# When the attention's first layer-norm statistics and normalisation run within a pass

**Profiler page.** How to read it: one execution, slowest core, us unless ns; L and a number is a source line. 1 busy time by engine, 2 the same in 40 slices (tenths; PEclk the granted TensorE clock), 3 DMA queues, 4 the chain that set the end, 5 groups by cost and what they waited for, 6 DMA issues and landing times.

```text
span 3893.0 us, 68598 instructions
## 1 busy us (share of the span) xinstructions
PE 3175.9 (82%) x17390; PEld 2022.7 (52%) x17390; DVE 2985.2 (77%) x5234; ACT 2417.3 (62%) x5390; POOL 2913.4 (75%) x3055
## 2 busy tenths in 40 slices
PE   5687888778889888988889888988889888777782
PEld 3233354335556555655556555655556555556672
DVE  2698989988898888888888888888898888822110
ACT  2454576456757766676756767676757767665451
POOL 1465667685769897888968897888968887976755
PEclk8788898789989998999989999999989998987996
DMA  3965656465869677886869677886869677856783
GB/s 83 221 148 136 151 131 163 121 160 138 223 172 256 162 206 197 229 216 160 232 178 249 167 203 201 229 218 161 228 186 252 165 196 204 234 157 181 236 243 109
DMA packets 420320, 730.00 MB, mean 188 GB/s; under 512 B 56203, under 2 KB 313814, under 8 KB 417750
## 3 DMA queue, kind: packets, MB, share of 16 engines
q1 hardware_dynamic: 302422, 484.13, 49.9%
q10 hardware_dynamic: 99072, 203.47, 17.1%
q0 software_dynamic: 18432, 37.93, 3.6%
HBM read 596.93 MB, written 100.07 MB: 179 GB/s over the span
## 4 chain that ended last, share of the span: by engine, by line
PE 25%; POOL 23%; issue 21%; DVE 15%; ACT 9%; DMA 3%; ACTq 2%; SPq 1%; POOLq 1%; DVEq 0%; PEldq 0%
POOL prod L698 11%; DVE state L1584 6%; PE ps_conv L901 6%; PE ps_main L967 5%; DVE ps_x L1571 3%; PE ps_g L1085 2%; POOL got L821 2%; POOL rows_in L798 2%; POOL hidden L810 2%; PE ps_g L1092 2%; PE ps_y L981 2%; PE ps_h L1073 2%; PE ps_x L915 2%; DMA dt_rep<-dt_dram 1%; ACT g_sb L1392 1%
## 5 line engine op out<-in xcount | busy, mean ns | idle before, releaser
L698 POOL TENSOR_TENSOR prod<-state,c_rep 128x384 f32<-128x384 f32 x1536 | 1534.4, 1008 | 587.3 <-DVE state L1584 569.3
L1584 DVE TENSOR_TENSOR_SCAN state<-dt_rep,carry,ps_x 128x384 f32<-128x384 f32 x1280 | 1285.1, 1004 | 0.0
L1571 DVE TENSOR_TENSOR ps_x<-ps_x,db_rep 128x384 f32<-128x384 f32 x1536 | 852.7, 555 | 243.0 <-PE ps_x L915 230.3
L1208 ACT ACTIVATE dt_rep<-dt_rep,vecs 128x768 f32<-128x768 f32 x768 | 718.3, 936 | 144.0 <-DMA dt_rep<-dt_dram 100.0
L915 PE MATMUL ps_x<-x_stack,copy 96*128 96x384 bf16 x1536 | 534.9, 350 | 304.1 <-DVE state L1584 300.7
L901 PE MATMUL ps_conv<-gx,w_conv 128*128 128x384 f32 x1728 | 690.6, 507 | 7.8 <-DVE parts L1601 4.6
L915 PEld LDWEIGHTS ps_x<-x_stack,copy 96*128 96x128 bf16 x1536 | 154.0, 100 | 680.5 <-DVE state L1584 491.4
L1392 ACT ACTIVATE g_sb<-ps_g,w_down 128x128 f32<-128x128 f32 x1032 | 305.0, 371 | 263.6 <-PE ps_g L1092 257.1
L901 PEld LDWEIGHTS ps_conv<-gx,w_conv 128*128 128x128 f32 x1728 | 302.1, 195 | 218.6 <-issue 131.8
L1073 PE MATMUL ps_h<-u_t,w_up 128*128 128x128 f32 x2064 | 329.0, 299 | 101.4 <-DVE silu L1801 77.8
L810 POOL TENSOR_TENSOR hidden<-g_sb,silu 128x384 f32<-128x384 f32 x344 | 344.4, 1001 | 81.2 <-ACT u_out L1398 72.1
(11 more groups left out here) (256 smaller groups left out, 4960.1 us busy)
## 6 DMA issues: line engine op xcount, KB each, us to landing
dt_rep<-dt_dram SPq DMA_DIRECT2D x384, 768.0 KB
w_up<-in_w_exp ACTq DMA_DIRECT2D x344, 384.0 KB, 5.1
w_down<-in_w_exp ACTq DMA_DIRECT2D x344, 193.5 KB
x_stack<-parts SPq DMA_DIRECT2D x576, 48.0 KB
u_in<-rows_in SPq DMA_DIRECT2D x344, 64.5 KB
rows_out<-u_out SPq DMA_DIRECT2D x344, 64.0 KB
dt_dram<-dt SPq DMA_DIRECT2D x192, 96.0 KB
qv<-in_x SPq DMA_DIRECT2D x48, 192.0 KB
```

The lines of the kernel that those rows point to most:

```text
L698: pool.tensor_tensor(prod[:, k % HS, :], state[:, k % HS, :], c_rep[:, c % 2, :], ALU.mult).then_inc(s_prod.sem, 1)
L1208: act.activation(dt_rep[:, g % XS, q:q + 2, :], dt_rep[:, g % XS, q:q + 2, :], ACT.Exp, scale=decay_rate).then_inc(s_decay.sem, 2)
L1571: dve.tensor_tensor(x_n, x_n, db_rep[:, c % 2, :], ALU.mult).then_inc(s_inflow.sem, 1)
L1584: dve.tensor_tensor_scan(state[:, k % HS, :], dt_rep[:, g % XS, q, :], ps_x[k % XB][:, 0:T], init, ALU.mult, ALU.add).then_inc(s_state.sem, 1)
```

**Old kernel.**

- median of 3 runs: 3892.0 us (3887.76 to 3893.32)
- the profiled execution: time, span: 3894.85 us, 3893.0 us
- mean granted TensorE clock: 0.906
- busy: TensorE, VectorE, GpSimd, ScalarE: 82%, 77%, 75%, 62%
- chain that ended last: TensorE, GpSimd, issue, VectorE, ScalarE: 25%, 23%, 21%, 15%, 9%
- product on GpSimd (line 698), 1536 times: 1008 ns each
- ScalarE waits for GpSimd's variance (line 728): 49.8 us in 22 waits
- VectorE's L1593 waits for ScalarE's copy of the convolution (line 1248): 69.9 us in 35 waits

**Computes.**

```python
x = x + conv_ref(_gn(x), ...)          # 8 images of 48 x 48 tokens, 128 channels; a scan over the 2304 tokens
t = _to_tokens(x)
t = t + attn_ref(_ln_t(t), ...)        # linear attention
t = t + ffn_ref(_ln_t(t), ...)         # 8 experts, the best 2 of each token

def attn_ref(x, norm_gamma, w_qkv, w_out, out_gamma):
    x = layer_norm(x, norm_gamma)
    qkv = jnp.einsum('bnc,fc->bnf', x, w_qkv)
    ...
```

**Change tried.** The first row statistics begin at step 27 instead of 24, so that GpSimd's parts are at steps 27, 29 and 31 and ScalarE's roots at 28 and 30. The six normalisations are at steps 31 to 36 instead of 30 to 35. The reload of `t1` (step 26) and the transposes (from step 32) stay.

```diff
-T_STAT, T_BACK, T_NORM = 24, 26, 30
+T_STAT, T_BACK, T_NORM = 27, 26, 31
```

**Forecast.** ScalarE was taken to set the pace early in each pass; 28 us saved would give 3864 us, but with most given back, 0.4 us a pass (3 us) was net: 3889 us, range 3866 to 3904.

**Outcome.** New time over old: 1.0053, so slower.

The changed kernel took 3908.46 us (median of 6 runs, 3902.99 to 3923.07), the kernel before 3889.88 us beside it (6 runs, 3885.46 to 3893.32): a ratio of 1.0053 over the runs, 95% interval 1.0034 to 1.0072 (the two medians alone give 1.0048). The change made the kernel slower by about half a per cent.

The account below looks back on a forecast made before the run.

Parts of the forecast that it names:

- Two of three table loads go, and VectorE's wait of 3.56 us with them: Early in each pass: ScalarE saves 2.57 us of table loads, VectorE's 3.56 us wait vanishes; 28 us over eight images.
- The gain is given back within ten steps: After the convolution's copy: most of the gain is lost within ten steps, leaving 0.4 us a pass, 3 us.
- GpSimd works without a pause, so the normalisation begins 1.6 us later: GpSimd's offsets come behind three more 1.0 us products, less a 1.35 us wait; first normalisation begins about 1.6 us later.
- The copy for the key projection lands within 1 us of where it was: ScalarE's copy of the first normalised chunk, needed by TensorE, lands between 1 us earlier and 1 us later.
- One normalisation fewer stands ahead of that copy: ScalarE's queue ahead of the key projection's copy: one normalisation fewer, 1.26 us, and one decay fewer.
- The strongest slower way: 1.5 us a pass at the first transpose, 3904 us: TensorE, in order, stands at the first transpose; each pass loses 1.5 us, 12 us in all, giving 3904 us.

**Why the prediction was wrong.**

The prediction was 3889 us with a range of 3866 to 3904 and put most of the chance on no change or faster; the kernel became 0.53% slower (ratio 1.0053, 1.0034 to 1.0072), outside the range.

The main cause, as the runs showed it: each pass first gains 2.8 us and is then 2.5 us late at step 40, because the first normalisation's offsets come too late from GpSimd, and with them ScalarE's copy of the first transposed chunk, which TensorE's key projection needs. With the offsets computed one step earlier, and all else as in the change, the kernel took 3895.45 us against 3895.72 for the kernel before beside it (ratio 1.0004, 0.9994 to 1.0015).

- *Two of three table loads go, and VectorE's wait of 3.56 us with them.* Right for the loads, of which the run has 14 fewer, and the wait is gone in the seven passes with an attention. But 3.56 us was its size in the last four of them; in the first three it was 1.1, 2.7 and 1.4 us. By step 30 a pass is 2.8 us ahead in the mean, which is 20 us in seven passes and not the 28 us of eight times 3.56. The Trainium skill, page "ScalarE: Activation LUTs", section "What ACT_TABLE_LOAD costs", gives 1283 ns for the load and 1380 ns for a drain with it. The trace agrees with the load (1.28 us) and not with the drain here: in the kernel before, a load begins at 2612.52 and the next operation at 2613.82, 1.30 us later, and the operation ahead of it had ended at 2612.50.
- *The gain is given back within ten steps.* Right in direction, and too small: a swing of 3.2 us a pass was reckoned with, which left 0.4 us, and from step 30 to step 40 it is 5.3 us, from 2.8 us ahead to 2.5 us late.
- *GpSimd works without a pause, so the normalisation begins 1.6 us later.* This term was mis-sized. In that pass it began 2.39 us later, counted from the end of the scan of step 24, and 2.5 us later in the mean of passes 1 to 7 (15.6 against 13.2 us behind that scan). The wait for the variance moved to a place ahead of the second copy of the convolution: VectorE waited 1.47 us for that copy, its scan came late, and GpSimd, which has that scan's product ahead of the offsets, waited 0.95 us. So GpSimd did not work without a pause in the changed kernel.
- *The copy for the key projection lands within 1 us of where it was.* This step failed. The key projection, which starts on that copy, began 1.5 us later (23.1 us behind the scan of step 24, against 21.6, mean of passes 1 to 7). Two ways to shorten this chain show that it decides. Earlier offsets alone bring that start to 21.2 us (ratio 1.0004). ScalarE's copies ahead of the normalisation of the same step bring it to 21.7 us (3892.24 us, ratio 0.9989, 0.9979 to 0.9999), and leave TensorE's wait of 3.23 us at the first transpose as it is. The second way also halves the loss told of next, and it was not tried in the kernel before.
- *One normalisation fewer stands ahead of that copy.* True, but the same shift puts one more ahead of a later copy, which the prediction did not count. TensorE then waits 1.28 us for the copy of the third chunk, and each pass loses 1.15 us at the scan of step 39. With the normalisation moved alone, statistics at step 24, this loss came without the late offsets: 3903.00 us, ratio 1.0020 (1.0008 to 1.0032).
- *The strongest slower way: 1.5 us a pass at the first transpose, 3904 us.* The right chain: TensorE began the first transpose 1.5 us later in the mean (17.0 against 15.5 us behind the scan of step 24). The second loss was not in it. With the statistics moved alone the kernel took 3908.73 us, ratio 1.0031 (1.0020 to 1.0042), and the two halves, statistics alone and normalisation alone, add to 1.0051, close to the 1.0053 of both.

Some of the size stays open. 2.5 us at step 40 in each of 7 passes are 17 us, near the 21 us that 0.0053 of 3890 us makes. But at a pass's end only 1.6 us are left in the mean, 11 us in all, and the single profiled execution is 9.9 us longer than that of before (3902.9 against 3893.0 us), while single executions of the changed kernel lie up to 20 us apart. And the ratios do not follow step 40 to the last 0.2%: with the normalisation moved alone step 40 is 0.4 us late, 3 us in all, where the ratio stands for 8 us; with the earlier offsets it is 0.6 us late, and the ratio is 1.0004. Where the difference goes was not found.

**What to carry to other kernels.**

When engines run fixed lists of steps in order, moving a chain later frees what stood behind its waits, but the chain's end still has a consumer at a fixed step: follow it to that consumer through every engine's list, with the work of other streams that stands in between. A shift by one step takes work from the queue ahead of one consumer and puts it ahead of another; look at both. Of two ways to repair a late chain the order within one step was here worth at least as much as a step (ratios 0.9989 and 1.0004): a copy that TensorE waits for belonged ahead of a normalisation that nobody needed yet.

**What was not expected of the hardware.**

TensorE's granted clock in the stretch behind its wait (views of stretches; the columns are busy us and instructions by engine, then the granted clock, DMA share and GB/s). The changed kernel:

```profile
2610.00:2618.00 8.00, 5.32 (x31) 2.81 (x29) 7.29 (x13) 4.56 (x8) 7.64 (x11) 1.00 0.65 159
2618.00:2626.50 8.50, 1.96 (x11) 0.46 (x12) 6.00 (x10) 4.82 (x14) 6.90 (x14) 0.78 0.98 234
2626.50:2629.50 3.00, 2.98 (x7) 1.85 (x8) 0.00 (x0) 1.95 (x5) 0.54 (x1) 0.50 0.46 89
```

The kernel before:

```profile
2613.00:2617.50 4.50, 0.75 (x6) 0.46 (x5) 2.40 (x5) 4.43 (x8) 3.07 (x6) 0.55 1.01 286
2617.50:2621.00 3.50, 2.78 (x12) 0.76 (x13) 3.50 (x7) 3.50 (x10) 2.87 (x6) 0.50 0.77 174
```

TensorE was busy for 1.96 of 8.5 us, and then ran at 0.50, the lower level of 1.2 GHz, with the transposes that had just been waited for and the delta projection behind them. The four matmuls of that projection took 2.65 us there, and the next four of the same line 1.46 us from 2636.95, at a granted clock of 1.00. The kernel before has its own stall in this pass (0.75 us busy of 4.5) and falls to 0.50 too. In the mean of passes 1 to 7 these four matmuls took 2.7 us in both kernels, so the clock is no difference between the two here; but in both the work right behind a stall of TensorE ran at the lower level.
